# Low parts of the states from a PSUM copy, GpSimd behind the cell sum, dense matmuls in fourteen slots, lag nine, no loops

## The chip, the core and the metric

One core of one Trainium2 chip. The metric is the device time of one execution in microseconds (us), the median of several runs; less is better. The core has TensorE (PE, its weight loads as PEld), VectorE (DVE), ScalarE (ACT), GpSimd (POOL) and SyncE (SP), which issues the transfers.

## The reference

x has 16 sequences of 512 steps with 512 features; cond has one row of 512 for each sequence. Four layers are added to x one after the other:

```python
# L0: an LSTM over time, h0 = cond
a = x_t @ Wx + b + h @ Wh           # 2048 columns: i, f, o, g
c = sigmoid(f) * c + sigmoid(i) * tanh(g);  h = sigmoid(o) * tanh(c)
# L1: a causal convolution of 16 taps whose weights are cond's row, two products with its result (Wp),
#     one with x (Ws), a scan of 64 states over time with a constant decay, a product with Wo
# L2: x + x @ (base + A_b B_b), A_b and B_b of rank 8, made from cond by an MLP (w1, w2)
# L3: a gated recurrence over time, h0 = cond
g = sigmoid(h @ Wh3.T + z_t @ Wz.T + b);  h = tanh(h * (1 - alpha) + g * z_t)
x = x + L0(x);  x = x + L1(x);  x = x + L2(x);  x = x + L3(x)
```

Nothing is reduced in precision as a whole: each fp32 operand of a matmul is split into a bf16 high part and a bf16 low part (the fp32 value less the high part), and three products of the four are summed.

## The kernel before

**Slots and chunks.** Time is cut into 32 chunks of S = 16 steps. A slot is one step of both recurrences: step n of L0 and, three chunks and LAG = 6 slots later, a step of L3, done together by the same instructions where both exist. Slot s of chunk c is n = 16 c + s. The chunks run from 0 to 35: L0 in chunks 0 to 31, the parts of L1 and L2 of a chunk in the one or two chunks after it, L3's step in slot (c, s) is 16 (c - 3) + s - LAG. L0 alone runs in chunks 0 to 2 and six slots of chunk 3, and L3 alone in the last 54 slots.

**A slot.** TensorE: `state_products` multiplies the states by the recurrent weights, first by the weights' low part for the gates f, i, g (L743, which needs the states' high part), then by their high part (L748, which needs the low part too), then the o gate (L754) and L3's gate (L763); `side_products` gives the dense matmuls of L1 and L2 that the tables name for this slot (L654, L777); `input_products` gives the next slot's products with the inputs (L712, L720, L729), into banks that ScalarE has first set to the biases (L523). VectorE: transposes the f, i, g bank (L1072), adds its halves (L1075), transposes and adds the o bank (L1078, L1081), multiplies (L1085, L1090) and adds to the new cell (the cell sum, L1095, semaphore cp_new). ScalarE takes its tanh (L571). VectorE then writes the states' high part (L1101), the fp32 state of L0 (L1105, 64 columns), and the low part from the fp32 states in SBUF and the high part (L1108). The next slot's L743 waits for L1101, its L748 for L1108.

**Side work.** VectorE's side work stands at two places of a slot, START (ahead of L1072) and MID (after L1095, while the tanh runs): taps of the convolution (L952, L955; table TAPS_AT), nine steps of the scan of L1 (L965 to L989), x2 tiles (L994), the low-rank part v of L2 (L1002 to L1008) and x3 tiles (L1016), which are L3's input. ScalarE makes the other half of the convolution's products (L541; PRODS_AT), which GpSimd adds up (L391), and the high parts. GpSimd adds L0's output to x (`window`, L404), makes the low parts (`low`, L372) and the output sums (L423). In a slot GpSimd waits first for the o gate's sums (b_sum); behind that stand the window sums of slots 0 and 1 and the first add; then it waits for the cell sum (cp_new), and behind that stand the other adds and all else. One bank, p_m, takes the L2 sums of output tiles 0 to 3 in turn, in the slots of L2_AT; 108 dense matmuls of 256 columns belong to a chunk. By slots 0 to 15 they are 10, 12, 10, 0, 0, 0, 0, 12, 0, 6, 6, 12, 10, 10, 10, 10.

**Order.** Each engine's order is written out by hand. Chunks 0 to 5 and 32 to 35 are unrolled, chunks 6 to 31 run on SyncE, GpSimd, ScalarE and VectorE in a loop of two chunks (`iterations`), TensorE's are all unrolled. In chunks 0 and 1 the weights of the low-rank part are loaded and split in the background (`background`).

**Buffers and waits.** `stage` holds the histories of h of both recurrences and z3 (L3's inputs), two chunks of each; `p_ol` is a PSUM bank whose first 256 columns hold the o gate, ones, 1 - alpha and L3's gate.

Of the kernel before, what the change touches and what calls it, by code (L numbers as in the profile page):

```python
# [21 lines left out]
LAG = 6  # L22
# [8 lines left out]
for _name, _n in (("cond", W1), ("conv_b", KT), ("bo", KT), ("b1", KT), ("ln_g", KT), ("ln_b", KT),  # L31
# [27 lines left out]
TAPS_AT = {(1, 0): 1, (1, 1): 1, (2, 0): 2, (2, 1): 1, (3, 0): 2, (4, 0): 2, (5, 0): 1, (6, 0): 1, (7, 0): 2, (7, 1): 1,  # L59
           (9, 0): 2, (9, 1): 1, (10, 0): 2, (10, 1): 1, (11, 0): 2, (11, 1): 1, (12, 1): 1, (13, 0): 2, (13, 1): 1,  # L60
           (14, 0): 2, (14, 1): 1, (15, 0): 2}
PRODS_AT = {1: 2, 2: 2, 4: 4, 5: 4, 6: 1, 7: 3, 8: 3, 9: 1, 10: 3, 11: 1, 12: 1, 13: 4, 14: 3}
# [3 lines left out]
L2_AT = {12: [(0, 0, 10)], 13: [(0, 10, 15), (1, 0, 5)], 14: [(1, 5, 15)], 15: [(2, 0, 10)],  # L66
         0: [(2, 10, 15), (3, 0, 5)], 2: [(3, 5, 15)]}
# [20 lines left out]
def cond_resid_kernel(nc, xT, cond_row, small, pieces, outT):  # L88
# [6 lines left out]
    with ctx:  # L95
# [99 lines left out]
        og, cpg = p_ol[:, 0:4 * W1], p_cpg[:, 0:3 * W1]  # L195
# [13 lines left out]
        h_split, h_f32 = sem("h_split"), sem("h_f32")  # L209
# [101 lines left out]
        def iterations(engine, body):  # L311
# [11 lines left out]
        def _(sync):  # L323
# [40 lines left out]
            iterations(sync, body)  # L364
# [5 lines left out]
        def _(pool):  # L370
# [65 lines left out]
            def body(c, p):  # L436
                for s in range(S):
# [21 lines left out]
                    if s in (1, 2, 4) and has_z(c, 1):  # L459
                        z_low(c, 1, 1 - p, {1: 1, 2: 2, 4: 3}[s])  # L460
# [19 lines left out]
            iterations(pool, body)  # L480
# [5 lines left out]
        def _(act):  # L486
# [105 lines left out]
            def body(c, p):  # L592
                for s in range(S):
# [3 lines left out]
                    if s in (1, 3) and has_z(c, 1):  # L597
                        z_high(c, 1, 1 - p, 2 if s == 1 else 3)
                    if s >= 14 and has_z(c):
                        z_high(c, 0, p, s - 14)  # L600
                    if s == 2 and has_z(c):
# [5 lines left out]
                    if s == 3 and has_z(c):  # L607
# [11 lines left out]
                    if s == 9 and has_z(c):  # L619
                        act.wait_ge(x2_done, KT * (c - 1))  # L620
                        nc.scalar.activation(x2_s[0][:, :], x2[:, :], ACT.Copy).then_inc(x2_hi, 1)
# [20 lines left out]
            iterations(act, body)  # L642
# [3 lines left out]
        def _(pe):  # L646
# [135 lines left out]
            def side_products(c, s):  # L782
# [6 lines left out]
                if (c, s) == (1, 9):  # L789
                    pe.wait_ge(piece_split, PLACED)  # L790
                    pe.wait_ge(lora_op, LORA_OPS)
                if s in L2_AT:
# [3 lines left out]
                if s == 1 and has_z(c):  # L796
                    pe.wait_ge(conv_lo, 2 * (c - 1))
                    three(p_p[:, 0:C], lambda a, k: wps(a, k), lambda b, k: tile(conv_s[b], k), range(KT),
                          True, True).then_inc(proj_mm, 1)
                if s == 7 and has_z(c):  # L800
                    pe.wait_ge(scan_op, SCAN_OPS * (c - 1))
# [399 lines left out]
```

## Time and profile before

| | |
|---|---|
| median of three runs | 3230.15 us (3229.14 to 3230.54) |
| the profiled execution | 3210.84 us, span of its instructions 3207.6 us |
| mean granted TensorE clock | 0.976 |
| busy over the span | PE 2889.9 us (90%), DVE 2573.6 (80%), ACT 1705.7 (53%), POOL 1340.3 (42%) |
| code of TensorE (q8) and of the others (q14) | 13.09 and 1.61 MB |

The busy shares are averages over slots with different limits: in some TensorE does the most, in some the round of the recurrence through three engines. The length of a slot is the distance between two starts of L1072.

### The profile page before, as it was taken

The numbers are of one execution on the slowest core, as the hardware profiler recorded it, in microseconds if no ns is written. First come the engines' busy times: TensorE is split into PE (matmuls) and PEld (weight loads), VectorE is DVE, ScalarE is ACT, GpSimd is POOL, SyncE is SP. The second block draws the span as 40 slices with busy tenths as digits, with TensorE's granted clock in tenths as the row PEclk, the third lists the DMA queues.
The fourth block names the chain that finished last, engine by engine and source line by source line (L and its number), as shares of the span: only waits on it lengthen the run. The fifth ranks groups of instructions, "written<-read, shape, count | busy, mean of one in ns | idle before, by whom it ended". The sixth has DMA issues, their size and how long they took to land.

```text
span 3207.6 us, 226889 instructions
## 1 busy us (share of the span) xinstructions
PE 2889.9 (90%) x102314; PEld 2157.9 (67%) x102314; DVE 2573.6 (80%) x7112; ACT 1705.7 (53%) x4793; POOL 1340.3 (42%) x1578
## 2 busy tenths in 40 slices
PE   4778999999999999999999999999999999999765
PEld 3546677777776677777667777676677777767553
DVE  5778888888888888888888888888888888888864
ACT  4556555555555555555555555555555555555532
POOL 1664444444434434444443444444444443444520
PEclk9999999999999999999999999999999999999875
DMA  4420000000000000000000000000000000000000
GB/s 187 158 85 22 17 18 18 25 25 25 18 24 18 23 20 24 25 24 18 25 18 18 24 25 25 18 25 18 18 24 25 24 19 23 25 18 18 17 16 15
DMA packets 19029, 97.17 MB, mean 30 GB/s; under 512 B 2017, under 2 KB 2017, under 8 KB 14961
## 3 DMA queue, kind: packets, MB, share of 16 engines
q1 hardware_dynamic: 18032, 82.46, 7.0%
q8 instruction: 799, 13.09, 1.6%
q14 instruction: 198, 1.61, 0.2%
HBM read 65.68 MB, written 16.78 MB: 26 GB/s over the span
## 4 chain that ended last, share of the span: by engine, by line
PE 60%; DVE 22%; ACT 8%; issue 6%; DMA 2%; POOL 1%; DVEq 0%; POOLq 0%; SPq 0%; ACTq 0%
PE p_fig L712 15%; PE p_fig L748 9%; PE p_fig L743 7%; PE p_m L777 6%; PE p_og L763 5%; PE p_og L720 5%; PE p_og L729 4%; PE p_og L754 4%; PE p_proj L654 4%; DVE gates_turned L1072 3%; DVE states_split L1108 2%; DVE o_gate_turned L1078 2%; DVE p_c_pre_g L1095 2%; DMA stage<-pieces_dram 2%; DVE fc_hl_ig_gz L1090 2%
## 5 line engine op out<-in xcount | busy, mean ns | idle before, releaser
L391 POOL TENSOR_TENSOR conv<-conv,conv_products 128x256 f32<-128x256 f32 x960 | 696.1, 739 | 1185.9 <-DVE o_gate_sums L1081 1096.9
L523 ACT ACTIVATE p_fig<-small_params 128x384 f32<-128x384 f32 x513 | 253.4, 494 | 894.2 <-DVE gates_turned L1072 889.0
L712 PE MATMUL p_fig<-wx_lo,x_split 128*32 128x384 bf16 x8192 | 429.2, 330 | 126.9 <-ACT p_fig L523 126.2
L1072 DVE STREAM_TRANSPOSE gates_turned<-p_fig 128x384 f32<-128x384 f32 x512 | 297.2, 581 | 232.9 <-PE p_fig L748 203.1
L748 PE MATMUL p_fig<-wh_hi,states_split 128*32 128x384 bf16 x8192 | 427.4, 328 | 37.0 <-DVE states_split L1108 33.4
L743 PE MATMUL p_fig<-wh_lo,states_split 128*32 128x384 bf16 x8192 | 430.5, 328 | 6.1 <-issue 2.1
L712 PE MATMUL p_fig<-wx_hi,x_split 128*32 128x384 bf16 x8192 | 425.2, 328 | 0.0
L541 ACT ACTIVATE conv_products<-stage,small_params 128x256 f32<-128x256 f32 x960 | 420.8, 497 | 0.0
L955 DVE SCALAR_TENSOR_TENSOR p_conv<-stage,small_params,p_conv 128x256 f32<-128x256 f32 x896 | 403.4, 478 | 0.7
L1108 DVE TENSOR_TENSOR states_split<-stage,states_split 128x128 bf16<-128x128 f32 (+1 forms) x566 | 319.7, 565 | 64.3 <-DVE stage L1105 6.3
L712 PEld LDWEIGHTS p_fig<-wx_lo,x_split 128*32 128x32 bf16 x8192 | 171.8, 96 | 285.6 <-ACT p_fig L523 163.2
L748 PEld LDWEIGHTS p_fig<-wh_hi,states_split 128*32 128x32 bf16 x8192 | 210.0, 97 | 186.8 <-DVE states_split L1108 88.1
L372 POOL TENSOR_TENSOR z_split<-stage,z_split 128x256 bf16<-128x256 f32 (+1 forms) x144 | 121.7, 847 | 428.5 <-DVE p_c_pre_g L1095 425.7
L712 PEld LDWEIGHTS p_fig<-wx_hi,x_split 128*32 128x32 bf16 x8192 | 220.6, 97 | 114.8 <-issue 0.6
L571 ACT ACTIVATE stage<-p_c_pre_g 128x128 f32<-128x128 f32 (+1 forms) x566 | 151.5, 268 | 261.3 <-DVE p_c_pre_g L1095 260.1
L1078 DVE STREAM_TRANSPOSE o_gate_turned<-p_og 128x256 f32<-128x256 f32 (+1 forms) x566 | 238.8, 422 | 58.2 <-PE p_og L763 55.8
L563 ACT ACTIVATE p_o_one_leak_gate<-o_gate_sums 128x128 f32<-128x128 f32 (+1 forms) x566 | 152.5, 269 | 234.6 <-DVE o_gate_sums L1081 232.4
L729 PE MATMUL p_og<-base_wz_lo,z_split 128*32 128x128 bf16 x8192 | 212.7, 225 | 47.8 <-ACT p_og L523 44.7
L743 PEld LDWEIGHTS p_fig<-wh_lo,states_split 128*32 128x32 bf16 x8192 | 191.8, 97 | 83.2 <-DVE states_split L1101 17.1
L763 PE MATMUL p_og<-wg_wp_ws_wo_lo,states_split 128*32 128x128 bf16 x8192 | 216.2, 225 | 27.2 <-DVE states_split L1108 24.5
L763 PE MATMUL p_og<-wg_wp_ws_wo_hi,states_split 128*32 128x128 bf16 x8192 | 223.6, 225 | 10.8 <-issue 9.9
L1095 DVE TENSOR_TENSOR p_c_pre_g<-fc_hl_ig_gz 128x128 f32<-128x128 f32 (+1 forms) x566 | 215.8, 381 | 19.5
(166 smaller groups left out, 6377.3 us busy)
## 6 DMA issues: line engine op xcount, KB each, us to landing
stage<-pieces_dram SPq DMA_DIRECT2D x20, 1024.0 KB, 5.1
x_in<-xT_dram SPq DMA_DIRECT2D x34, 512.0 KB, 3.3
x_res<-xT_dram SPq DMA_DIRECT2D x32, 512.0 KB, 3.4
out_dram<-stage SPq DMA_DIRECT2D x32, 512.0 KB, 3.0
stage<-pieces_dram SPq DMA_DIRECT2D x4, 2048.0 KB, 10.2
stage<-pieces_dram SPq DMA_DIRECT2D x1, 768.0 KB, 15.6
small_params<-small_dram SPq DMA_DIRECT2D x1, 620.0 KB, 3.4
x_res<-pieces_dram SPq DMA_DIRECT2D x1, 256.0 KB, 16.4
```

Source lines behind the costliest of these rows:

```text
L391: nc.gpsimd.tensor_tensor(t, t, prod[:, (n % RING) * C:(n % RING + 1) * C], ALU.add).then_inc(conv_add, 1)
L541: ins = nc.scalar.activation(prod[:, (n % RING) * C:(n % RING + 1) * C], src, ACT.Identity, scale=w)
L712: mm(rows(p_a, j, 0, NA), x_stat(pn, k, sn), gates(wx, a, k, j, 0, NA), start=False, stop=False, skip_group_check=True)
L729: mm(rows(p_b, j, P, P), z_stat(q, k, t), wzs(a, k, j), start=False, stop=False, skip_group_check=True)
L743: mm(rows(p_a, j, 0, NA), hs[:, k * HS:k * HS + 2 * B], gates(wh, 1, k, j, 0, NA), start=False, stop=False, skip_group_check=True)
L748: ins = mm(rows(p_a, j, 0, NA), hs[:, k * HS + B:k * HS + 3 * B], gates(wh, 0, k, j, 0, NA), start=False, stop=k == KT - 1, skip_group_che ...
L763: ins = mm(rows(p_b, j, P, P), hs[:, (KT + k) * HS + at:(KT + k) * HS + at + 2 * B], wgs(a, k, j), start=False, stop=a == 0 and k == KT - ...
L955: ins = stt(tile(p_c if j < TAPS - 1 else conv, k), src, w, tile(p_c, k), ALU.mult, ALU.add)
L1072: nc.vector.transpose(tza[:, :], p_a[:, 0:NA]).then_inc(a_turn, 1)
L1078: nc.vector.transpose(tzb[:, lo * P:hi * P], p_b[:, lo * P:hi * P]).then_inc(b_turn, 1)
L1095: tt(cpg[:, lo * W1:hi * W1], mm_[:, lo * W1:hi * W1], mm_[:, (2 + lo) * W1:(2 + hi) * W1], ALU.add).then_inc(cp_new, 1)
L1108: tt(h_v[:, lo * KT:hi * KT, 2, :].rearrange("p (x k) b -> p x k b", k=KT), parts_at(h0_at, h3_at, lo, hi).rearrange("p x (k b) -> p x k b ...
```

## The change

- `LAG` is 9 instead of 6: L3 runs three slots later, 57 slots after L0's last.
- The tables TAPS_AT, PRODS_AT and L2_AT are new. The dense matmuls by slot are now 8, 8, 8, 9, 9, 10, 0, 0, 6, 6, 6, 6, 8, 8, 8, 8: the projection (Wp), Wo's products and the low-rank ones are cut into two slots each, and the L2 tiles run over into slots 0 to 5 of the next chunk. All four x3 tiles are made in the next chunk (X3_AT), in slots 0, 2, 5 and 6.
- The scan's steps, x2 tiles and v steps on VectorE and ScalarE's work for them are one or two slots later.
- GpSimd waits in every slot for the cell sum only, and all its adds and the window sums of slots 0 and 1 stand behind that. Its output sums are in slots 12 and 13 instead of 8 and 9, the low parts of x in slots 12 and 13 instead of both in 12.
- Both new states are written in fp32 into PSUM (`h_new`, free columns of `p_ol`); L1108 reads them there, and a copy of L0's state into `stage` follows behind it.
- `iterations` is plain Python: no engine has a loop.

```diff
-LAG = 6
+LAG = 9
-L2_AT = {12: [(0, 0, 10)], 13: [(0, 10, 15), (1, 0, 5)], 14: [(1, 5, 15)], 15: [(2, 0, 10)],
-         0: [(2, 10, 15), (3, 0, 5)], 2: [(3, 5, 15)]}
+L2_AT = {12: [(0, 0, 2)], 13: [(0, 2, 4)], 14: [(0, 4, 12)], 15: [(0, 12, 15), (1, 0, 5)],
+         0: [(1, 5, 13)], 1: [(1, 13, 15)], 2: [(2, 0, 2)], 3: [(2, 2, 11)], 4: [(2, 11, 15), (3, 0, 5)], 5: [(3, 5, 15)]}
+X3_AT = {0: 0, 2: 1, 5: 2, 6: 3}
...
-        og, cpg = p_ol[:, 0:4 * W1], p_cpg[:, 0:3 * W1]
+        og, cpg, h_new = p_ol[:, 0:4 * W1], p_cpg[:, 0:3 * W1], p_ol[:, 4 * W1:6 * W1]
...
-            for c in range(6):
-                body(c, c % 2)
-            with engine.Fori(6, NCH - 1, 2) as c:
-                body(c, 0)
-                body(c + 1, 1)
-            for c in range(NCH, NCH + 4):
+            for c in range(NCH + 4):
                 body(c, c % 2)
...
                     if slot:
-                        pool.wait_ge(b_sum, n + 1)
+                        pool.wait_ge(cp_new, n + 1)
                     if s in (0, 1) and has_mid(c):
                         window(c, p, 2 + s)
-                    conv_adds(c, adds[:1])
-
-                    if slot:
-                        pool.wait_ge(cp_new, n + 1)
-                    conv_adds(c, adds[1:])
+                    conv_adds(c, adds)
...
-                    if s in (8, 9) and has_out(c):
-                        output(c, p, s, s - 8)
-                    if s == 10 and has_z(c):
+                    if s in (12, 13) and has_out(c):
+                        output(c, p, s, s - 12)
+                    if s == 11 and has_z(c):
...
-                    if s == 12 and has_l0(c):
-                        x_low(c + 2, 1 - p, 0)
-                        x_low(c + 2, 1 - p, 1)
-                    if s == 15 and has_z(c):
-                        z_low(c, 0, p, 0)
+                    if s in (12, 13) and has_l0(c):
+                        x_low(c + 2, 1 - p, s - 12)
...
+                if s in (1, 2) and has_z(c):
+                    if s == 1:
+                        pe.wait_ge(conv_lo, 2 * (c - 1))
+                    ins = three(p_p[:, 0:C], lambda a, k: wps(a, k), lambda b, k: tile(conv_s[b], k),
+                                range(2 * (s - 1), 2 * s), s == 1, s == 2)
...
+                if s in (12, 13) and has_z(c):
+                    if s == 12:
+                        pe.wait_ge(x2_lo, 2 * (c - 1))
...
                 if has_z(c):
-                    if (s, place) == (3, MID):
+                    if (s, place) == (4, MID):
                         scan_step(c, 0)
-                    if (s, place) == (4, MID):
+                    if (s, place) == (5, MID):
                         scan_step(c, 1)
-                    if (s, place) == (5, START):
+                    if (s, place) == (6, START):
                         scan_step(c, 2)
                         scan_step(c, 3)
-                    if (s, place) == (5, MID):
+                    if (s, place) == (7, START):
                         scan_step(c, 4)
-                    if (s, place) == (6, START):
                         scan_step(c, 5)
+                    if (s, place) == (7, MID):
                         scan_step(c, 6)
-                    if (s, place) == (6, MID):
+                    if (s, place) == (8, START):
                         scan_step(c, 7)
-                    if (s, place) == (7, START):
                         scan_step(c, 8)
...
-                    if l0:
-                        tt(stage[:, h0_at:h0_at + W1], og[:, 0:W1], tanhc, ALU.mult).then_inc(h_f32, 1)
-                        dve.wait_ge(h_f32, n + 1)
+                    tt(parts_of(h_new, 2)[:, lo:hi], og_v[:, lo:hi], parts_at(0, h3_at, lo, hi), ALU.mult).then_inc(h_made, 1)
+                    dve.wait_ge(h_made, n + 1)
                     dve.wait_ge(h_split, 2 * n + 3)
                     tt(h_v[:, lo * KT:hi * KT, 2, :].rearrange("p (x k) b -> p x k b", k=KT),
-                       parts_at(h0_at, h3_at, lo, hi).rearrange("p x (k b) -> p x k b", b=B),
+                       parts_of(h_new, 2)[:, lo:hi].rearrange("p x (k b) -> p x k b", b=B),
                        h_v[:, lo * KT:hi * KT, 1, :].rearrange("p (x k) b -> p x k b", k=KT),
                        ALU.subtract).then_inc(h_split, 1)
+                    if l0:
+                        nc.vector.tensor_copy(stage[:, h0_at:h0_at + W1], h_new[:, 0:W1]).then_inc(h_f32, 1)
```

## Rows read from the trace of the kernel before

**Rows 1.** Windows: stretch, us, PE, PEld, DVE, ACT, POOL busy, clock, DMA.

```profile
600.00:1500.00 900.00, 849.75 (x30956) 638.71 (x30948) 748.08 (x2068) 490.14 (x1394) 381.09 (x467) 1.00 0.06 22
```

**Rows 2.** Chain of waits, chunk 15: start, us, engine, tile, line, count.

```profile
1511.00 0.65 PE p_fig L743 x16
...
1513.19 1.20 PE p_m L777 x10
...
1516.69 0.65 PE p_fig L743 x16
```

**Rows 3.** Timeline, L1072: 385 starts from chunk 6 to 30, chunk 16's first nine.

```profile
599.74 0.58 DVE L1072 STREAM_TRANSPOSE gates_turned<-p_fig 128x384 f32<-128x384 f32 x1 [1.41 <-PE p_fig L748]
...
1524.91 0.58 DVE L1072 STREAM_TRANSPOSE gates_turned<-p_fig 128x384 f32<-128x384 f32 x1 [2.27 <-issue]
...
1529.95 0.58 DVE L1072 STREAM_TRANSPOSE gates_turned<-p_fig 128x384 f32<-128x384 f32 x1
...
1535.87 0.58 DVE L1072 STREAM_TRANSPOSE gates_turned<-p_fig 128x384 f32<-128x384 f32 x1 [1.23 <-PE p_fig L748]
...
1541.57 0.58 DVE L1072 STREAM_TRANSPOSE gates_turned<-p_fig 128x384 f32<-128x384 f32 x1 [0.67 <-PE p_fig L748]
...
1546.59 0.58 DVE L1072 STREAM_TRANSPOSE gates_turned<-p_fig 128x384 f32<-128x384 f32 x1 [0.24 <-PE p_fig L748]
...
1552.22 0.58 DVE L1072 STREAM_TRANSPOSE gates_turned<-p_fig 128x384 f32<-128x384 f32 x1
...
1558.89 0.57 DVE L1072 STREAM_TRANSPOSE gates_turned<-p_fig 128x384 f32<-128x384 f32 x1
...
1565.06 0.56 DVE L1072 STREAM_TRANSPOSE gates_turned<-p_fig 128x384 f32<-128x384 f32 x1
...
1570.33 0.58 DVE L1072 STREAM_TRANSPOSE gates_turned<-p_fig 128x384 f32<-128x384 f32 x1 [0.33 <-PE p_fig L748]
...
2821.85 0.58 DVE L1072 STREAM_TRANSPOSE gates_turned<-p_fig 128x384 f32<-128x384 f32 x1 [2.38 <-issue]
```

**Rows 4.** Timeline, L1072 in chunk 5, which no loop runs.

```profile
536.39 0.58 DVE L1072 STREAM_TRANSPOSE gates_turned<-p_fig 128x384 f32<-128x384 f32 x1 [0.17 <-PE p_fig L748]
...
542.75 0.57 DVE L1072 STREAM_TRANSPOSE gates_turned<-p_fig 128x384 f32<-128x384 f32 x1
...
548.61 0.56 DVE L1072 STREAM_TRANSPOSE gates_turned<-p_fig 128x384 f32<-128x384 f32 x1
```

**Rows 5.** By line: minimum, median and maximum ns of one.

```profile
L1108 DVE TENSOR_TENSOR states_split<-stage,states_split x566: 224/498/3530, 56.2 to 3201.7; 128x128 bf16<-128x128 f32 x153, 128x64 bf16<-128x64 f32 x36
...
L1101 DVE TENSOR_TENSOR states_split<-p_o_one_leak_gate,stage x566: 219/291/294, 55.8 to 3201.4; 128x128 bf16<-128x128 f32 x153, 128x64 bf16<-128x64 f32 x36
...
L1095 DVE TENSOR_TENSOR p_c_pre_g<-fc_hl_ig_gz x566: 232/449/662, 55.2 to 3200.8; 128x128 f32<-128x128 f32 x153, 128x64 f32<-128x64 f32 x36
...
L988 DVE TENSOR_TENSOR y_lo<-v_bt,y_hi x32: 410/944/952, 285.6 to 3090.0; 64x256 bf16<-64x256 f32 x32
```

**Rows 6.** Timeline of slots 3 and 4 of chunk 16, three engines.

```profile
1543.40 0.73 POOL L391 TENSOR_TENSOR conv<-conv,conv_products 128x256 f32<-128x256 f32 x1 [4.00 <-DVE o_gate_sums L1081]
...
1545.47 0.87 DVE L955 SCALAR_TENSOR_TENSOR p_conv<-stage,small_params,p_conv 128x256 f32<-128x256 f32 x2
...
1546.65 1.28 ACT L611 ACT_TABLE_LOAD   x1
```

**Rows 7.** Timeline, GpSimd: two low parts of x2.

```profile
1584.42 2.34 POOL L372 TENSOR_TENSOR x_lo<-x,x_hi 128x512 bf16<-128x512 f32 x2 [0.24 <-DVE p_c_pre_g L1095]
```

**Rows 8.** DMA queue q14 (code): packets, MB, share; 300 to 600, 600 to 1500.

```profile
q14 instruction: 14, 0.11, 0.1%
...
q14 instruction: 62, 0.51, 0.2%
```

**Rows 9.** Timeline, L1078 in the last slots, where only L3 runs.

```profile
3182.05 0.32 DVE L1078 STREAM_TRANSPOSE o_gate_turned<-p_og 128x128 f32<-128x128 f32 x1 [1.24 <-PE p_og L763]
...
3185.57 0.32 DVE L1078 STREAM_TRANSPOSE o_gate_turned<-p_og 128x128 f32<-128x128 f32 x1 [1.24 <-PE p_og L763]
```

More of the change, by code:

```diff
@@ L596, in body @@
                         background(S * c + s - BG_ACT)
[L597 to L601, printed above, removed]
+                    if s in X3_AT and has_z(c, 1):
+                        z_high(c, 1, 1 - p, X3_AT[s])
+                    if s == 3 and has_z(c):
                         act.wait_ge(proj_mm, c - 1)
@@ L791, in side_products @@
                     pe.wait_ge(lora_op, LORA_OPS)
+                if s in (1, 2) and has_z(c):
[3 more added lines that the diff above has]
+                                range(2 * (s - 1), 2 * s), s == 1, s == 2)
+                    if s == 2:
+                        ins.then_inc(proj_mm, 1)
+                if s in (8, 9) and has_z(c):
+                    pe.wait_ge(scan_op, SCAN_OPS * (c - 1))
+                    for ot in range(2 * (s - 8), 2 * (s - 7)):
+                        three(p_m[ot // 2][:, (ot % 2) * C:(ot % 2 + 1) * C], lambda a, k: wos(a, ot),
+                              lambda b, k: y_s[b][:, :], (0,), True, True).then_inc(wo_mm, 1)
+                if s in (10, 11) and has_mid(c):
+                    if s == 10:
+                        pe.wait_ge(win_lo, 2 * c)
+                    ins = three(p_p[:, C:2 * C], lambda a, k: wss(a, k), lambda b, k: tile(win_s[b], k),
+                                range(2 * (s - 10), 2 * (s - 9)), s == 10, s == 11)
+                    if s == 11:
+                        ins.then_inc(u_mm, 1)
+                if s in (12, 13) and has_z(c):
+                    if s == 12:
+                        pe.wait_ge(x2_lo, 2 * (c - 1))
+                    ins = three(p_p[:, 0:C], lambda a, k: lra[a][:, k * P:(k + 1) * P], lambda b, k: tile(x2_s[b], k),
+                                range(2 * (s - 12), 2 * (s - 11)), s == 12, s == 13)
+                    if s == 13:
+                        ins.then_inc(v_mm, 1)
                 if s in L2_AT:
@@ L795, in side_products @@
                             layer(c, 0 if s >= 12 else 1, ot, lo, hi)
[L796 to L801, printed above, removed]
-                    for ot in range(KT):
-                        three(p_m[ot // 2][:, (ot % 2) * C:(ot % 2 + 1) * C], lambda a, k: wos(a, ot),
-                              lambda b, k: y_s[b][:, :], (0,), True, True).then_inc(wo_mm, 1)
-                if s in (9, 10) and has_mid(c):
-                    if s == 9:
-                        pe.wait_ge(win_lo, 2 * c)
-                    ins = three(p_p[:, C:2 * C], lambda a, k: wss(a, k), lambda b, k: tile(win_s[b], k),
-                                range(2 * (s - 9), 2 * (s - 8)), s == 9, s == 10)
-                    if s == 10:
-                        ins.then_inc(u_mm, 1)
-                if s == 11 and has_z(c):
-                    pe.wait_ge(x2_lo, 2 * (c - 1))
-                    three(p_p[:, 0:C], lambda a, k: lra[a][:, k * P:(k + 1) * P], lambda b, k: tile(x2_s[b], k),
-                          range(KT), True, True).then_inc(v_mm, 1)
             pe.wait_ge(piece_split, PLACES)
@@ L1013, in x3_tile @@
                 dve.wait_ge(l2_mm, KT * (c - 2 - d) + ot + 1)
-                if ot == 0 and not (isinstance(c, int) and c < 4):
-                    dve.wait_ge(out_done, 2 * (c - 3))
+                if ot == 0 and not (isinstance(c, int) and c - d < 4):
+                    dve.wait_ge(out_done, 2 * (c - 3 - d))
                 stt(by_step(z3, p)[:, ot], tile(x2, ot).rearrange("p (t b) -> p t b", b=B), 2.0,
```

48 lines of the change are left out of this document (21 added, 27 removed).

## The prediction

> **What bounds the kernel now.** I read first the busy time by stretch. In the steady part TensorE is busy 849.75 of 900 us at a granted clock of 1.00, VectorE 748.08 of 900, ScalarE and GpSimd about half [rows 1]. A busy share of 94% does not say that TensorE is the limit, so I then read one slot in the chain of waits: L743 starts at 1511.00 and again at 1516.69, and between them the chain stays on TensorE, with ten dense matmuls (L777) taking 1.20 us [rows 2]. Such a slot is TensorE's. Third come the starts of the first transpose of a slot, L1072, once per slot [rows 3]: their distances are the slots' lengths. Slot 1 (1529.95 to 1535.87) has twelve dense matmuls and takes 5.92; slot 2 has ten and takes 5.70. So a dense matmul costs 0.11 and a slot bound by TensorE takes 4.60 + 0.11 x its dense matmuls. Against that rule slot 3 with none takes 5.02, slot 4 with none 5.63, slot 5 with none 6.67, slot 6 with none 6.17 and slot 7 with twelve only 5.27 [rows 3]. A chunk has 108 dense matmuls, so TensorE's floor is 16 x 4.60 + 108 x 0.11 = 85.5 us; chunks 6 to 29 average (2821.85 - 599.74) / 24 = 92.6 [rows 3]. These 7.1 us per chunk are what a better order can give. They lie in slots 3 to 9, where TensorE has too little to do and the recurrence's own round, or VectorE's and ScalarE's side work, sets the length, while slots 0 to 2 and 11 to 15 are filled with ten or twelve.
>
> Two smaller losses: the medians by slot over those 24 chunks sum to 91.5 (slots 0 and 15 taken as the mean of even and odd chunks), so 1.1 per chunk are stray delays; and at the loop's back edge L1072 has idle time put down to "issue", 2.27 us, where the slot takes 6.86 instead of 5.70 and the next 5.04 [rows 3]: net 0.5 per two chunks.
>
> **Spreading the dense matmuls.** The new table gives slots 0 to 15 the counts 8 8 8 9 9 10 0 0 6 6 6 6 8 8 8 8, again 108. By the rule: seven slots with 8 take 5.48 each, 38.4 together; two with 9, 11.2; one with 10, 5.70; slots 9 to 11 with 6, 15.8. Sum 71.0 for thirteen slots. Each has to be above what the other engines need. The round without TensorE's load was 5.02 in slot 3. From L1072 at 1541.57 to the work put at a slot's start, L955 at 1545.47, VectorE needs 3.90 with one side instruction inside [rows 3, 6]; the taps in a new slot are one of some 0.45 in the middle, and two, 0.87 together [rows 6], at the start: 4.8 to 4.9. That stays under 5.26. ScalarE's table loads for the logarithm are in slot 3 before; the second starts at 1546.65 and takes 1.28, so it ends 1.34 after the next L1072 at 1546.59 [rows 3, 6], and the next gate function waits: that is slot 4's 5.63. Moved to slot 4, whose TensorE time is now 5.59 instead of 5.02, most of that excess is covered by the longer slot and the rest by slot 5's ten matmuls. I cost it at nothing; without this cover it is 0.6 per chunk.
>
> **Slots 6 to 8.** Here no or few dense matmuls stand beside the scan, so VectorE sets the length. Slot 6 gets an x3 tile in the middle and, ahead of the next slot, the small scan step, the scan and one tap; before, slot 5 had small step, scan, product and tap and took 6.67, or 6.36 in the unrolled chunk 5 (536.39 to 542.75) [rows 3, 4]. From 6.36 go the product (0.5), the wait of the blocked L1108 (0.3, below) and 0.1 of L1095; the small step, no longer in the middle, adds 0.3; x3 lies under the wait for the tanh: 5.75. Slot 7 gets that product in the middle, then cast, low part (L988, median 0.944) and a tap [rows 5]: before, slot 6 had the cast in the middle, the low part and two taps and took 6.17, or 5.86 unrolled (542.75 to 548.61) [rows 3, 4]. Less a tap (0.4) and L1108's wait (0.3), plus the cast at the start (0.3) and 0.2 by which the product outlasts the tanh: 5.65. Slot 8 with two x2 tiles and one tap follows with TensorE partly ahead: 5.05. Sum 16.4, the whole chunk 87.5.
>
> **Low parts from PSUM.** L1108 reads two SBUF tensors: 224 min, 498 median, 3530 max ns. L1101, of the same width but with a PSUM input, is never above 294 [rows 5]. I conclude that GpSimd holds off only the first kind. The new L1108 reads the PSUM copy: 0.29 always. In its way comes h_made, twice as wide as the L1105 that it replaces, and behind it a copy of 64 columns of some 0.2. By the neighbouring instructions the new pair costs 0.1 to 0.2 of VectorE's time where L1108 was short, and saves up to 0.3 where it waited. The second copy has no reader within 0.6 us but the window sums, once a chunk. Bounds per chunk: from all saved in the five slots that VectorE set (-1.5) to all lost in the three new ones (+0.6); I take it as contained in the three values above. Here a page speaks against the edit: the Trainium skill, "VectorE: DVE Perf Modes", section on the TRN2 errata, gives a read from PSUM 62 more cycles of fixed cost than one from SBUF. The row disagrees, since the uncontended minimum of the SBUF form and the PSUM form do not differ by that at equal width; by the rule the three VectorE slots would be longer by some 0.13 each, an estimate from that page, about 10 us in all.
>
> **GpSimd behind the cell sum.** Its first add started early: 1543.40, released by the o gate's sums, and L1095 (two SBUF inputs) takes 449 ns in the median, where L1101, as wide, takes 291 [rows 5, 6]. With GpSimd behind it the round gets 0.15 shorter; TensorE's slots hide it. What pays is that GpSimd starts about 1 us later: queued behind the new wait are window sums, adds, and the lows of conv, x2, x and z. Two low parts take 2.34 [rows 7]; TensorE comes to its dense matmuls some 0.8 after L1072 (1513.19, where L743 with 0.65 and L748 with as much run from 1511.00) [rows 2]; the cell sum is ready 2.65 to 2.9 after L1072. In slot 0 a window sum (0.73) and the conv lows end 2.9 + 0.7 + 2.4 = 6.0 after it, and the projection in slot 1 wants them at 5.48 + 0.8 = 6.3; in slot 11 an add of 0.73 and the x2 lows end at 2.65 + 0.8 + 2.4 = 5.85, against 5.26 + 0.8 = 6.1. Both fit, with 0.2 to 0.3 to spare. Bound: 0 to 2 us per chunk; I take 0.
>
> **No loops.** The back edge's 0.25 per chunk goes, and unrolled chunk 5 shows VectorE's slots 0.3 shorter [rows 3, 4]. Code traffic: the queue of the small engines' instructions moved 14 packets in 300 us of unrolled chunks and 62 in 900 us of the loop, 4.7 against 6.9 per 100 us [rows 8]. So unrolling brings no more fetching; bounds from -0.5 to +0.5 per chunk, taken as 0 beyond what is counted.
>
> **Lag nine.** Three more slots at the end, each 3.52 (3182.05 to 3185.57) [rows 9], 10.6; in the tail h_made stands in the round of 57 slots at about 0.2, 11.4; contended L1108 and output halves there give back about 8. Net +14. In chunk 3 three slots lose the L3 part: -6.
>
> **The sum.** Steady chunk 87.5 + 1.1 strays = 88.6, against 92.6: -4.0 x 26 chunks (6 to 31) = -104. Chunks 4 and 5, unrolled before, about -3.2 each: -6. Chunk 3: -6. Chunk 2: -2. Chunks 0 and 1, where low parts of 1.6 us go but transfers and GpSimd's casts set the round: -4 (bounds -15 to +3). Tail +14. Total -108, rounded to -110: the profiled execution of 3210.84 (span 3207.6) would be 3101. The runs' median is 3230.15, 19.3 above the profiled one; I keep that distance and predict 3120.
>
> **Rivals.** (1) GpSimd's lows come late: each of the two margins is 0.2 to 0.3, and one slipped add is 0.73. With 0.5 of waiting in slots 1 and 12 and 0.8 more in slots 6 to 8, chunks are 1.8 longer: 28 x 1.8 = 50, 3170. For it speaks that everything is queued behind one wait; against, that GpSimd is busy 381.09 of 900 us in all [rows 1]. (2) More than the sum: strays vanish and slots 6 and 7 come to 5.2, 1.9 less per chunk: 3067; the floor of 85.5 allows it. (3) The PSUM copy does not free L1108: it stays at 0.57 in the mean and h_made and the copy come on top, 0.5 in each of four VectorE slots: 28 x 2 = 56, 3176. L1101's maximum of 294 speaks against it. (4) Slower than before: TensorE, denser than now, is granted less clock. Every slot of 5.5 us is then longer in proportion; with 0.90 a chunk takes 9.5 us more, 28 x 9.5 = 266, 3386. It decides once the mean falls under 0.95, since 4.0 of 85.5 is 4.7%. Against it: 1.00 over 900 us at 94% busy [rows 1].
>
> **Chances.** My forecast, own range 3090 to 3150: 0.57. Rival 1: 0.17. Rival 2: 0.13. Rival 3: 0.08. Rival 4: 0.04; 0.01 for no change. The range 3070 to 3180 leaves out rival 4 and half of rival 2. A measurement of this kernel tells about 0.2% (6.5 us) from no change. Faster 0.95, same 0.01, slower 0.04.
>
> **What would show it.** L1072's distances: 5.48 in slots 0, 1, 2 and 12 to 15, 5.26 in slots 9 to 11, 5.6 to 5.8 in slots 6 and 7, sum 88.6. L1108 at 0.29 with hardly a spread; L1095 at 0.30; no idle "issue" of 2 us before L1072 every second chunk; 3.7 us per tail slot. The prediction is wrong if TensorE waits for conv_lo or x_lo, if slots 6 and 7 stay above 6, or if waits by "issue" grow.

## The result, and the profile after

The changed kernel takes 3202.56 us in the median of five runs (3196.66 to 3213.52), the kernel before 3230.54 in five on the same chip: a ratio of 0.9916, 95% interval 0.9893 to 0.9939. That is 28 us less, where 110 were predicted, and outside the range of 3070 to 3180. The profiled execution took 3196.66, its span is 3194.9 us.

Where the 12.7 us between the two spans lie, by the starts of the first transpose of a slot (L1072 before, L1058 now):

| stretch | before | after | difference | predicted |
|---|---|---|---|---|
| start to chunk 6 | 599.7 | 589.7 | -10.0 | -18 |
| chunks 6 to 29 | 2222.1 | 2210.8 | -11.3 | -96 |
| chunk 30 to the start of L0's last slot | 177.8 | 175.2 | -2.6 | -8 |
| from the start of L0's last slot to the end | 207.9 | 219.2 | +11.3 | +14 |

The steady part has the miss: a chunk went from 92.6 to (2800.52 - 589.71) / 24 = 92.1 us. The timeline of the changed kernel, L1058: the first and the last of the 385 starts from chunk 6 to 30, and the starts of slots 6 to 9 and 13 to 15 of chunk 16 (compare [rows 3]):

```profile
589.71 0.58 DVE L1058 STREAM_TRANSPOSE gates_turned<-p_fig 128x384 f32<-128x384 f32 x1 [1.15 <-PE p_fig L735]
...
1546.22 0.58 DVE L1058 STREAM_TRANSPOSE gates_turned<-p_fig 128x384 f32<-128x384 f32 x1 [0.51 <-PE p_fig L735]
...
1551.95 0.57 DVE L1058 STREAM_TRANSPOSE gates_turned<-p_fig 128x384 f32<-128x384 f32 x1
...
1558.45 0.57 DVE L1058 STREAM_TRANSPOSE gates_turned<-p_fig 128x384 f32<-128x384 f32 x1
...
1563.36 0.58 DVE L1058 STREAM_TRANSPOSE gates_turned<-p_fig 128x384 f32<-128x384 f32 x1
...
1585.86 0.58 DVE L1058 STREAM_TRANSPOSE gates_turned<-p_fig 128x384 f32<-128x384 f32 x1 [1.65 <-PE p_fig L735]
...
1592.33 0.57 DVE L1058 STREAM_TRANSPOSE gates_turned<-p_fig 128x384 f32<-128x384 f32 x1
...
1598.47 0.58 DVE L1058 STREAM_TRANSPOSE gates_turned<-p_fig 128x384 f32<-128x384 f32 x1 [1.15 <-PE p_fig L735]
...
2800.52 0.58 DVE L1058 STREAM_TRANSPOSE gates_turned<-p_fig 128x384 f32<-128x384 f32 x1 [1.15 <-PE p_fig L735]
```

Read as distances: 1546.22 to 1551.95 is slot 6 with 5.73 (predicted 5.75), 1551.95 to 1558.45 slot 7 with 6.50 (predicted 5.65), 1558.45 to 1563.36 slot 8 with 4.91 (5.05), 1585.86 to 1592.33 slot 13 with 6.47 (5.48), 1592.33 to 1598.47 slot 14 with 6.14 (5.48). Of the 24 steady chunks the shortest of each slot are 5.48, 5.48, 5.48, 5.59, 5.59, 5.70, 5.73, 6.47, 4.91, 5.26, 5.26, 5.26, 5.48, 6.45, 4.91, 5.48: in slots 0 to 5, 9 to 12 and 15 to 0.01 what the prediction has, in slots 13 and 14 not (6.45 and 4.91 for twice 5.48). Their sum is 88.5. But the means are higher in nearly every slot (5.90 in slot 2, 6.03 in slot 3, 5.82 in slot 15; slot 14 of chunk 16 above took 6.14 where its shortest is 4.91). A chunk is 3.6 us longer than the sum of its shortest slots. The prediction allowed 1.1 for such stray delays, and the difference is the larger half of the miss. (Its 1.1 was taken from medians, which is kinder: by the shortest of each slot the kernel before has 92.6 - 90.2 = 2.4. A run below finds 1.1 for it in another way.)

By line, minimum, median and maximum ns, of the changed kernel (L1093 is the L1108 of [rows 5], L1081 its L1095, L981 its L988; L979 is the cast ahead of it, L1001 the low part of v):

```profile
L1093 DVE TENSOR_TENSOR states_split<-p_o_one_leak_gate,states_split x569: 224/292/294, 55.4 to 3189.0; 128x128 bf16<-128x128 f32 x152, 128x64 bf16<-128x64 f32 x38
...
L1081 DVE TENSOR_TENSOR p_c_pre_g<-fc_hl_ig_gz x569: 232/299/302, 54.4 to 3188.0; 128x128 f32<-128x128 f32 x152, 128x64 f32<-128x64 f32 x38
...
L979 DVE CAST y_hi<-v_bt x32: 275/970/1181, 284.7 to 3071.0; 64x256 bf16<-64x256 f32 x32
...
L981 DVE TENSOR_TENSOR y_lo<-v_bt,y_hi x32: 417/1266/1270, 285.3 to 3071.3; 64x256 bf16<-64x256 f32 x32
...
L1001 DVE TENSOR_TENSOR lora_v_lo<-conv,lora_v_hi x32: 426/1264/1270, 313.9 to 3094.3; 128x256 bf16<-128x256 f32 x32
```

The low part of the states is at 292 in the median and never above 294; the cell sum fell from 449 to 299. Both edits do what they say. The scan's result pays: its low part went from 944 to 1266, its cast from 276 to 970, and v's low part, 426 before, to 1264.

TensorE's waits from 600 to 2800 us (who waits, for whom, us in total, times, the longest), before and after:

```profile
PE p_fig L712 <- ACT p_fig L523: 77.0, 120, 1.4
...
PE p_fig L748 <- DVE states_split L1108: 20.4, 85, 0.3
...
PE p_og L763 <- issue: 9.1, 21, 1.4
```

```profile
PE p_fig L699 <- ACT p_fig L512: 42.3, 80, 1.4
...
PE p_og L750 <- issue: 35.1, 63, 1.2
...
PE p_proj L641 <- issue: 4.7, 8, 2.0
...
PE p_og L741 <- issue: 4.5, 14, 0.5
```

Its waits for ScalarE's bias and for the low part went down, as meant. The waits put down to "issue", in which it waited for nothing that the profile shows, sum to 17.1 us before and 53.4 after.

In the tail a slot takes 3.65 us (L1064, the L1078 of [rows 9]):

```profile
3172.18 0.32 DVE L1064 STREAM_TRANSPOSE o_gate_turned<-p_og 128x128 f32<-128x128 f32 x1 [1.24 <-PE p_og L750]
...
3175.83 0.32 DVE L1064 STREAM_TRANSPOSE o_gate_turned<-p_og 128x128 f32<-128x128 f32 x1 [1.24 <-PE p_og L750]
```

### The profile page after: what moved, and what is told of

Its sections match the earlier page's. It is cut to its first block, busy times and chain, and to the rows that moved or that the text cites. A ratio compares the mean times of both kernels' runs of the same rounds, so it can differ in the third digit from the quotient of the medians.

```text
span 3194.9 us, 222490 instructions
## 1 busy us (share of the span) xinstructions
PE 2886.4 (90%) x102314; PEld 2181.3 (68%) x102314; DVE 2549.7 (80%) x7696; ACT 1720.8 (54%) x4801; POOL 1326.6 (42%) x1578
## 3 DMA queue, kind: packets, MB, share of 16 engines
q8 instruction: 800, 13.11, 1.7%
## 4 chain that ended last, share of the span: by engine, by line
PE 68%; DVE 19%; ACT 4%; issue 4%; DMA 2%; POOL 2%; DVEq 0%; SPq 0%; POOLq 0%; ACTq 0%
PE p_fig L699 18%; PE p_fig L730 9%; PE p_fig L735 8%; PE p_og L750 7%; PE p_og L707 6%; PE p_m L764 6%; PE p_og L716 5%; PE p_og L741 5%; PE p_proj L641 4%; DVE gates_turned L1058 2%; DMA stage<-pieces_dram 2%; DVE o_gate_turned L1064 1%; DVE p_conv L948 1%; DVE p_c_pre_g L1081 1%; ACT p_fig L512 1%
## 5 line engine op out<-in xcount | busy, mean ns | idle before, releaser
L387 POOL TENSOR_TENSOR conv<-conv,conv_products 128x256 f32<-128x256 f32 x960 | 678.3, 732 | 1409.1 <-DVE p_c_pre_g L1081 1409.1
L1058 DVE STREAM_TRANSPOSE gates_turned<-p_fig 128x384 f32<-128x384 f32 x512 | 297.0, 580 | 280.2 <-PE p_fig L735 274.2
L735 PE MATMUL p_fig<-wh_hi,states_split 128*32 128x384 bf16 x8192 | 429.5, 326 | 3.5 <-issue 3.5
L948 DVE SCALAR_TENSOR_TENSOR p_conv<-stage,small_params,p_conv 128x256 f32<-128x256 f32 x896 | 412.3, 480 | 0.0
L1064 DVE STREAM_TRANSPOSE o_gate_turned<-p_og 128x256 f32<-128x256 f32 (+1 forms) x569 | 239.5, 421 | 92.0 <-PE p_og L750 90.4
L735 PEld LDWEIGHTS p_fig<-wh_hi,states_split 128*32 128x32 bf16 x8192 | 231.2, 97 | 109.8 <-issue 5.3
L750 PE MATMUL p_og<-wg_wp_ws_wo_lo,states_split 128*32 128x128 bf16 x8192 | 225.4, 225 | 39.1 <-DVE states_split L1093 28.2
L750 PE MATMUL p_og<-wg_wp_ws_wo_hi,states_split 128*32 128x128 bf16 x8192 | 231.9, 225 | 30.2 <-issue 29.5
L368 POOL TENSOR_TENSOR z_split<-stage,z_split 128x256 bf16<-128x256 f32 (+1 forms) x144 | 138.5, 964 | 200.7 <-DVE p_c_pre_g L1081 200.7
L741 PE MATMUL p_og<-wh_hi,states_split 128*32 128x128 bf16 x8192 | 213.7, 219 | 6.4 <-issue 6.2
L741 PE MATMUL p_og<-wh_lo,states_split 128*32 128x128 bf16 x8192 | 214.7, 219 | 4.9 <-issue 4.2
```

The lines of the kernel that those rows point to most:

```text
L387: nc.gpsimd.tensor_tensor(t, t, prod[:, (n % RING) * C:(n % RING + 1) * C], ALU.add).then_inc(conv_add, 1)
L735: ins = mm(rows(p_a, j, 0, NA), hs[:, k * HS + B:k * HS + 3 * B], gates(wh, 0, k, j, 0, NA), start=False, stop=k == KT - 1, skip_group_che ...
L741: ins = mm(rows(p_b, j, 0, P), hs[:, k * HS + at:k * HS + at + 2 * B], gates(wh, a, k, j, NA, P), start=False, stop=a == 0 and k == KT - 1 ...
L750: ins = mm(rows(p_b, j, P, P), hs[:, (KT + k) * HS + at:(KT + k) * HS + at + 2 * B], wgs(a, k, j), start=False, stop=a == 0 and k == KT - ...
L948: ins = stt(tile(p_c if j < TAPS - 1 else conv, k), src, w, tile(p_c, k), ALU.mult, ALU.add)
L1058: nc.vector.transpose(tza[:, :], p_a[:, 0:NA]).then_inc(a_turn, 1)
```

## What the waits by issue are

Four rows of the changed kernel's timeline, TensorE, each with such a wait in brackets:

```profile
696.61 0.51 PE L699 MATMUL p_fig<-wx_lo,x_split 128*32 128x384 bf16 x8 [0.67 <-issue]
...
707.85 0.23 PE L750 MATMUL p_og<-wg_wp_ws_wo_hi,states_split 128*32 128x128 bf16 x1 [0.92 <-issue]
...
1103.43 0.35 PE L750 MATMUL p_og<-wg_wp_ws_wo_hi,states_split 128*32 128x128 bf16 x12 [0.48 <-issue]
...
1114.39 0.30 PE L750 MATMUL p_og<-wg_wp_ws_wo_lo,states_split 128*32 128x128 bf16 x8 [0.41 <-issue]
```

I counted the instructions between such rows. The windows view of the stretches from one wait to a later one (columns as in [rows 1]; the numbers in brackets are the counts of matmuls and of weight loads):

```profile
676.32:688.30 11.98, 11.10 (x384) 8.21 (x384) 8.12 (x27) 4.59 (x15) 6.46 (x8) 1.00 0.02 4
...
696.61:707.85 11.24, 10.03 (x385) 7.96 (x385) 7.33 (x23) 5.71 (x18) 2.58 (x4) 1.00 0.02 4
...
1103.43:1114.39 10.96, 10.55 (x384) 7.94 (x384) 8.99 (x28) 6.17 (x18) 5.61 (x8) 1.00 0.02 5
```

384 + 384 = 768 = 3 x 256 (the second stretch has one more of each, as the windows are cut to 0.01 us). Between 600 and 2900 us there are 80 such waits of over 0.3 us. Counted in the trace, from each of them to the next it is a whole number of 128 matmuls, to within one, and each matmul has its weight load: so 256 instructions, or a multiple. The page has 204628 matmuls and weight loads of TensorE and for its code queue q8 13.11 MB in 800 packets: 64 bytes each, 256 to a packet. So the waits stand at the borders of blocks of code. That TensorE waits there for the next packet, the packets' own times in the trace show: all 78 waits of over 0.3 us between 600 and 2800 us end 1.2 to 1.6 us after a packet of q8 has landed, while packets start 3.6 us apart in the median. In the nine traces of this document that have such waits, that of the kernel before among them, there are 1048, and every one ends 1.1 to 1.7 us after a landing.

This queue from 600 to 2800 us, before and after (packets, MB, share):

```profile
q8 instruction: 590, 9.67, 1.7%
```

```profile
q8 instruction: 593, 9.72, 1.8%
```

2200 / 590 = 3.73 us per block before and 2200 / 593 = 3.71 after; a chunk is 24.8 blocks. This quotient alone proves nothing, since the same code in nearly the same time gives nearly the same pace, whatever sets the time; it takes kernels with more and with less code to tell. But the row was in the trace before, and I hadn't read it.

My theory from here: the code arrives at one block in some 3.7 us, and a chunk can't be shorter than 24.8 of them. The rival: the stray delays come from VectorE or GpSimd, from the data transfers, or from the unrolled code of the other engines, and q8's pace only follows.

## The experiments

Each comparison has its own runs of the kernel before on the same chip. These differ: its median was 3230.5 in the first, and 3274.6, 3259.4 and 3262.0 in the three below. Ratios are to these. The record names one chip for each of the three below and none for the first, so differences between chips and differences between comparisons can't be told apart here.

**Fewer instructions, the same time.** In four of TensorE's products of 128 columns the low pass goes over one quarter of the rows; this is the first of the four places:

```diff
                     for a in (1, 0):
                         for k in range(KT):
-                            for j in range(KT):
+                            for j in range(KT) if a == 0 else (0,):
                                 mm(rows(p_b, j, 0, P), x_stat(pn, k, sn), gates(wx, a, k, j, NA, P), start=False,
```

> The changed kernel with 96 of the some 400 TensorE instructions of a slot left out and TensorE's time kept: the low pass of the four products of 128 columns (L707, L716, L741, L750) is done for the first quarter of the rows only, so it has 4 matmuls one behind the other in place of 16 that run four abreast. Part of the low-part products is thus left out of the computation. Theory (TensorE's code arrives too slowly: its 53 us of waits by issue between 600 and 2800 us stand at every 256th instruction): these waits go nearly all, the mean chunk falls from 92.1 to 88.6 to 89.5 us, the whole to 3110 to 3140. Rival (the stray delays come from VectorE, GpSimd or the data transfers): slots stay as they are, 3190 to 3210.

> The kernel before with the same part of the low-part products left out (L720, L729, L754, L763, low pass, first quarter of the rows only). Theory of the code supply: of its 92.6 us per chunk only the 1.1 of stray delays go, because in slots 3 to 9 TensorE waits for others and its code has time to arrive: 3195 to 3210, so that the two kernels are then 80 to 100 us apart in place of 28. Rival: 3225 to 3235, and they stay 28 apart.

The changed kernel so altered took 3098.01 us (3095.76 to 3098.75), ratio 0.9469 (0.9437 to 0.9500); the kernel before so altered 3174.65 (3173.78 to 3175.57), ratio 0.9703 (0.9672 to 0.9735). Both are below the stretches that I had named, by 12 and 20 us; the mechanism is as expected. TensorE's waits of the first in full, its code queue, and its first and last L1058:

```profile
PE p_fig L699 <- ACT p_fig L512: 59.4, 100, 1.4
...
PE p_m L641 <- DVE y_lo L981: 12.1, 25, 0.5
...
PE p_fig L730 <- DVE states_split L1087: 0.4, 2, 0.2
```

```profile
q8 instruction: 468, 7.67, 1.5%
```

```profile
582.93 0.58 DVE L1058 STREAM_TRANSPOSE gates_turned<-p_fig 128x384 f32<-128x384 f32 x1 [1.13 <-PE p_fig L735]
...
2707.26 0.58 DVE L1058 STREAM_TRANSPOSE gates_turned<-p_fig 128x384 f32<-128x384 f32 x1 [1.13 <-PE p_fig L735]
```

No wait by issue is left, a block has 4.70 us, and a chunk takes (2707.26 - 582.93) / 24 = 88.5, each slot within 0.04 of the shortest of the full kernel. Its length is the sum of the shortest slots, 88.5: all stray delay went with the waits for code. The kernel before goes from 92.6 to 91.5: 1.1 of its strays were code supply too. With the code out of the way the two kernels are 76.6 us apart, 2.4%.

**More instructions, the same columns.**

```diff
-                                mm(rows(p_a, j, 0, NA), x_stat(pn, k, sn), gates(wx, a, k, j, 0, NA), ...)
+                                for at, w in ((0, NA // 2), (NA // 2, NA // 2)) if a else ((0, NA),):
+                                    mm(rows(p_a, j, at, w), x_stat(pn, k, sn), gates(wx, a, k, j, at, w), ...)
```

> The changed kernel with 32 more TensorE instructions in a slot (8%) and the same columns: the low pass of the f, i, g input products (L699) in two matmuls of 192 columns for each of 384. Theory of the code supply: 2 more blocks of 256 instructions per chunk at the 3.4 to 3.6 us that lie between two fetches, less what slack is left: 3 to 6 us per chunk, 3280 to 3370. Rival: 3195 to 3215.

3454.24 us (3449.07 to 3466.38), ratio 1.0554 (1.0517 to 1.0591): 8% more instructions cost more than the highest value that I had named. A chunk takes 101.3 us. Two of its waits (L751 and L742 are the L750 and L741 above) and its code queue:

```profile
PE p_og L751 <- issue: 78.6, 82, 2.0
...
PE p_og L742 <- issue: 38.5, 72, 1.1
```

```profile
q8 instruction: 582, 9.54, 1.8%
```

2200 / 582 = 3.78 us per block; 26.8 blocks make 101.3. The slots' shortest values are still those of the changed kernel to 0.05 (slot 2 to 0.13, sum 88.9), so where the code is there, the two half matmuls take no longer than the whole one. A block takes somewhat longer here than in the first comparison. That this is also why the kernel before took 3274.6 is likely but not shown, as it wasn't profiled here.

**The changed kernel once more, and with its loops.**

> The changed kernel itself, on the chip of the three that follow. The kernel before took 3230 us in one comparison and 3275 in the other, the version with fewer TensorE instructions 3098 and little spread. Theory of the code supply: what differs between chips is the pace at which TensorE's code arrives, so the distance of the two kernels is not the same on every chip: between 0.985 and 0.995 of before. Rival (clock or memory of the chip): the ratio is 0.9916 again within 0.002.

> The changed kernel with the loop of two chunks put back on SyncE, GpSimd, ScalarE and VectorE. Theory (TensorE's own code supply sets the pace): the back edge's 1.2 us per two chunks is largely hidden, since its code catches up in that time: 0 to 12 us above the changed kernel. Rival (the unrolled code of the other engines slows TensorE's fetches): 10 to 40 us below it.

The changed kernel: 3241.80 (3234.80 to 3252.19), ratio 0.9934 (0.9909 to 0.9960); its interval holds the first ratio, so the theory isn't told from the rival by the ratio. What the trace shows is the pace: 582 blocks in 2200 us and a chunk of 93.9 us (in the slowest of the five executions), where the same program had 593 and 92.1 in the first comparison. With the loops put back: 3250.99 (3246.11 to 3255.83), ratio 0.9972 (0.9958 to 0.9985), 9 us above the unrolled one, in the range of the theory; a chunk takes 93.9, with 583 blocks. The rival had it 10 to 40 us faster. The unrolled code of the other engines does not hold TensorE's up.

**The parts of the change, with the code out of the way.**

> The version with fewer TensorE instructions (part of the low-part products left out, as in after_fewer), and in it the states' low parts taken from SBUF again, as before the change. With the code supply out of the way the price of the edit can be seen: L1108 blocked by GpSimd costs 0.3 to 0.5 in each of slots 6, 7 and 13 and a wait of TensorE in some others: 1.0 to 2.5 us per chunk, 3125 to 3170 us against 3098. Rival (the PSUM copy is worth nothing, its extra instruction eats the gain): 3085 to 3105.

> The version with fewer TensorE instructions (part of the low-part products left out), and in it GpSimd waits for the o gate's sums and does its first add and the window sums there, as before the change. L1081 goes back to 0.45 us, 0.15 longer, in slots with adds; GpSimd's lows end 0.7 us earlier in slot 13. In my reading TensorE's slots hide the first and the second gives 0.3 in slot 13: 3085 to 3105 against 3098. Rival (the order is what the gain hangs on): over 3115.

With L1108's operands back in SBUF: 3172.31 (3170.31 to 3175.43), 74 us above 3098. Its low part is now L1094, the mean of 569:

```profile
L1094 DVE TENSOR_TENSOR states_split<-stage,states_split 128x128 bf16<-128x128 f32 (+1 forms) x569 | 419.6, 737 | 20.8 <-DVE stage L1091 1.4
```

737 ns where the PSUM form takes 292. The slots that grow are 6 (5.77 to 6.41), 8, 11, 12, 13 and 14 (0.3 to 0.4 each), 0 (0.2) and 7 (0.1), together 2.6 us per chunk, 2 us above the stretch that I had named in the whole. I had three slots on my list; in the others TensorE's products with the weights' high part (L735) wait for it: they start 0.3 to 0.6 us later in each of slots 0, 6, 8 and 11 to 14, where the low part takes 0.8 to 1.3 us.

With GpSimd's early wait put back: 3081.08 (3080.11 to 3081.99), 17 us less than 3098 and 4 below what I had named. Slot 13 falls from 6.47 to 6.06, since GpSimd's low parts end sooner there; the rest is at the start (chunk 2 begins at 245.0 in place of 248.5 us) and in the tail. So this edit, which shortened L1081 by 0.15, costs more than it brings. The 3098 comes from the second comparison and these two from the third; since such kernels spread by 0.1% only and do not wait for code, I compare them all the same.

**Repairs.** The scan's result and the low-rank part in PSUM, two taps moved, then GpSimd's early wait too:

```diff
-           (6, 0): 1, (7, 0): 1, (8, 0): 1, (8, 1): 1, (9, 1): 1, (10, 1): 1, (11, 0): 2, (11, 1): 1, (12, 0): 2,
-           (12, 1): 1, (13, 0): 2, (13, 1): 1, (14, 0): 1, (14, 1): 1, (15, 0): 2}
+           (6, 0): 1, (7, 0): 1, (8, 1): 1, (9, 1): 1, (10, 0): 1, (10, 1): 1, (11, 0): 2, (11, 1): 1, (12, 0): 2,
+           (12, 1): 1, (13, 0): 2, (13, 1): 1, (14, 1): 1, (15, 0): 2, (15, 1): 1}
...
-        y = vbt
...
-        vm = conv[:, 0:C]
...
+        y, vm = p_p[0:N, 0:C], p_p[:, 0:C]
```

> The changed kernel with two edits: the scan's result y and the low-rank part v are written in PSUM (the free half of p_proj), so that their casts and low parts (L979, L981, L998, L1001) no longer read two SBUF tensors, and two taps leave slots 7 and 13 for slots 9 and 15. Theory (in slots 7 and 13 VectorE is held off by GpSimd's low parts: L979 0.97 for 0.28, L981 1.27 for 0.94, L1001 1.27 for 0.43 us): slot 7 falls from 6.49 to 5.0 to 5.4 and slot 13 from 6.46 to 5.48, 1.5 us per chunk together since slots 8 and 14 follow; but if the code supply sets the pace, only 0.5 of it is seen in the mean chunk: 3165 to 3190. Rival (code supply is no limit): 1.5 x 28 = 42 less, 3160 or lower.

> The changed kernel with three edits: the scan's result y and the low-rank part v in PSUM, two taps moved out of slots 7 and 13, and GpSimd's early wait for the o gate's sums put back. Its floor without code limits would be some 86.5 us per chunk (see the version with fewer instructions). Theory: TensorE's 24.8 blocks of code per chunk arrive at 3.7 to 3.8 us each, 92 to 94 us, whatever the order of the rest; only the start and the end get 8 us shorter: 0.984 to 0.992 of before. Rival (the pace of the code is no floor): the 2 us per chunk are seen, 0.975 or less.

> The kernel of the run named best with a quarter fewer TensorE instructions (part of the low-part products left out, as in after_fewer). Slots 7 and 8 fall from 11.4 to 10.2 together and 13 and 14 from 11.0 to 10.9: 86.5 to 87.2 us per chunk, 3035 to 3060 us. If it does, and best does not move against the changed kernel, the code supply takes the whole gain.

The first took 3234.67 (3226.01 to 3242.16), ratio 0.9885 (0.9846 to 0.9924), with all three edits 3237.23 (3221.33 to 3242.84), ratio 0.9919 (0.9896 to 0.9942): not to be told from the change itself (0.9916 and 0.9934). The first missed the times that I had named, 3165 to 3190; these came from a comparison in which blocks arrived sooner, and as ratios to its kernel before, 0.980 to 0.987, they reach into the lower part of the interval. The rival, 3160 or lower, is 0.978 or less by ratio and lies outside it. (The entry (10, 0) of the table stands ahead of slot 10's first transpose, so its tap lengthens slot 9.) The scan's result read from PSUM does what it was meant to: in all 32 chunks of the first version its cast takes 0.41 us and its low part 0.42, where the changed kernel has 0.97 and 1.27 in the median. The price is in the cast, which takes 0.28 from SBUF when nothing holds it off. With a quarter fewer instructions the version of three edits took 3039.42 (3037.54 to 3040.06), ratio 0.9318 (0.9299 to 0.9337), and 86.8 us per chunk; slot 7 is at 4.91, slot 13 at 5.47. So the edits work, to 0.1, and the full kernel gets nothing of it: 93.5 us per chunk, and its code queue

```profile
q8 instruction: 585, 9.58, 1.8%
```

has 3.76 us per block.

**The one edit alone, and small transfers.** The PSUM copy in the kernel before:

> The kernel before with the states' low parts taken from the PSUM copy, the one edit alone. Without the code limit the edit was worth 74 us in the changed kernel. Theory: here it ends at the same floor as the whole change, a chunk at 24.8 blocks x 3.7 to 3.8 us: 0.990 to 0.997 of before. Rival (the spread of the dense matmuls and the lag carry the gain): 0.998 or more. Second rival (no floor): 0.98 or less.

> The changed kernel with the transfers of each chunk (two loads, one store) cut to an eighth; most of x is thus not loaded and most of the result not stored. Theory (a block of code takes its 3.7 us by itself): waits by issue as before, 0.988 to 0.996 of the kernel before. Rival (data transfers hold the code up): three transfers of 3 us per chunk no longer delay a block, 1 to 3 us per chunk less, 0.965 to 0.982.

The kernel before with the copy took 3245.72 (3235.07 to 3260.29), ratio 0.9957 (0.9937 to 0.9976). Its shortest slots sum to 88.4, 1.8 less than before, and its mean chunk is 93.8, with 3.77 us per block: the same floor. This one edit has about half of what the whole change brings; the interval of the difference is wide. With the transfers cut to an eighth: 3235.25 (3227.71 to 3235.88), ratio 0.9913 (0.9891 to 0.9935), 93.2 us per chunk and 3.75 us per block:

```profile
q8 instruction: 586, 9.60, 1.8%
```

The data transfers don't set the pace, though they may lengthen single waits: in the changed kernel one of 2.0 us begins at 2441.15, 3.3 us behind the issue of a load. With small transfers the longest wait is 1.2, in the eight traces with full ones it is 1.2 to 2.0: that fits, and is too little to show it.

## Why the prediction was wrong, by its own steps

**What bounds the kernel.** The rule 4.60 + 0.11 per dense matmul held to 0.01 for the shortest of 11 of the 13 slots that it was used for; slots 13 and 14 are below. The step that failed is the one built on it: "TensorE's floor is 16 x 4.60 + 108 x 0.11 = 85.5 us; ... these 7.1 us per chunk are what a better order can give". TensorE's busy time is not its only floor. Its code comes at one block in 3.7 us, a chunk is 24.8 blocks, and that is 92 us in the first comparison, half a microsecond under the 92.6 that the kernel had, and 93 to 94 in the later ones. The other term that failed is the strays: the 1.1 us, which I carried over as a constant, were the beginning of this wait, and became 3.6. The kernel before did not show it much. As I read it, the next blocks arrived while TensorE waited in slots 3 to 9, and spreading the dense matmuls took these rests away: in the median TensorE entered a block 1.9 us after its landing before and 1.5 after the change, where 1.1 to 1.2 is the least in either. So the kernel before was hardly ahead of its limit.

**No loops.** I looked at code traffic, at q14 alone, and concluded that unrolling brings no more fetching. For that queue it holds (99 packets from 600 to 2800 us, 153 before), and the version with loops shows that the unrolling did no harm. But the queue that mattered was the one beside it. Here a page stands against the traces: the Trainium skill, "Runtime: NRT & Kernel Launch", section Instruction fetch mechanics, says that fetching is hidden because instructions are issued more slowly than the memory of the sequencer fills. Here it isn't hidden, as the 1048 waits show: in every slot 128 matmuls of 128 columns, with as many weight loads, are started in some 1.8 us: a whole block of code, where one arrives in 3.7.

**Slots 6 to 8 and 13.** Slot 6 was right (5.73 for 5.75), slot 7 wrong by 0.82 (6.47 for 5.65), slots 13 and 14 by 0.40 together, and slot 8 is 0.14 shorter than forecast (4.91): the mis-sized term is GpSimd's hold on VectorE's side work, which I left unchanged. The prediction has L988 at "median 0.944" and the cast at 0.3. Slot 7 of the changed kernel:

```profile
1555.52 2.34 POOL L368 TENSOR_TENSOR conv_lo<-stage,conv_hi 128x512 bf16<-128x512 f32 x2
...
1555.86 0.97 DVE L979 CAST y_hi<-v_bt 64x256 bf16<-64x256 f32 x1
...
1556.87 1.27 DVE L981 TENSOR_TENSOR y_lo<-v_bt,y_hi 64x256 bf16<-64x256 f32 x1
```

GpSimd's two low parts, which now begin 0.3 us before the cast, hold off first the cast (0.97) and then the low part (1.27). What no longer waits (L1093) leaves GpSimd's work where it was, and the next reader of two SBUF tensors, or the next copy within SBUF, meets it. All this together is the 1.0 by which 88.5 exceeds the 87.5 of the prediction.

**Low parts from PSUM.** The mechanism was right and bounded too narrowly: -1.5 to +0.6 us per chunk, where the edit took 1.8 off the sum of the kernel before's shortest slots and is worth 2.6 in the changed kernel without the code limit. The 62 extra cycles that the Trainium skill, "VectorE: DVE Perf Modes", section on the TRN2 errata, gives a read from PSUM are not seen: 292 ns in the PSUM form at full width, 291 the shortest of the SBUF form before.

**GpSimd behind the cell sum.** TensorE's waits for GpSimd stayed out, as forecast; the price taken as 0 was 17 us without the code limit.

**Lag nine and the tail.** +11.3 for +14: a slot grew by 0.13 (3.52 to 3.65), not by 0.2. **Start:** chunks 0 to 2 came as forecast (-4.1 and -2.1); chunks 3 to 5 gave 3.8 in place of 12. Between the two versions with fewer instructions it is 6.5, so the code supply takes a part of what is missing there and the rest was costed too high.

**The rivals.** None was what happened. Rival 1 had the nearest size, 3170, and another place; of rival 4, "TensorE, denser than now", the thought was near, but what it ran out of is code, not clock: the granted clock stayed at 1.00.

With the code limit out of the way the change is worth 76.6 us; with it, 28. So some 33 of the 110 were forecast too high on grounds other than code.

## What to carry to other kernels

Before costing a better order, divide the code queue's packets of TensorE into the time: when its pace per block is the same in kernels that differ in their number of instructions, or close to what stalls elsewhere show, fewer instructions pay and a better order does not. Waits by "issue" that lie a whole number of blocks apart say the same. Small matmuls are dear in this respect: those of 128 columns here take a third of the time of those of 384 and as much code. And when an instruction is taken out of the way of GpSimd's reads, look for the next one that reads two SBUF tensors and will stand in that place.

## What the runs showed of the hardware

- TensorE's code came at one block of 256 instructions (16 KB) in 3.71 to 3.78 us in every kernel that waited for it, whether its chunk took 92 or 101 us, with or without the data transfers. Where it had time it fetched at 4.6 to 4.9. In none of the 14 traces do two packets from 600 to 2800 us start less than 3.2 us apart. A packet's own transfer takes 1.0 us in the median, and where TensorE waited the next one started 2.1 us after its end or later, so most of the 3.7 is not transfer. What it is, and why the pace differs between comparisons by some 2%, stays open; no run here tells.
- 8% more TensorE instructions with the same columns made the kernel 6.2% longer than the changed one by their ratios (1.0554 to 0.9934), 24% fewer made it 4.7% shorter (0.9469 to 0.9934). The changed kernel's ratio is from another comparison than these two.
- A VectorE instruction that reads two SBUF tensors waited up to 0.9 us behind GpSimd's in the steady part (L981, 1.27 for 0.42), and a cast within SBUF 0.7 in the median (0.97 for 0.28). With a PSUM operand, none of the 569 of L1093 took more than 294 ns, and the scan's low part took 0.42 every time.
